# A clip's mean square from the variance of its centred rows, and one ScalarE table load less per turn

### What does this kernel compute?

```python
def _layernorm(x, axis=-1, eps=1e-05):
    m = jnp.mean(x, axis=axis, keepdims=True)
    v = jnp.var(x, axis=axis, keepdims=True)
    return (x - m) / jnp.sqrt(v + eps)
...
def _forward(x, norm_w, W_in, ...):
    r = x
    rms = jnp.sqrt(jnp.mean(x * x, axis=-1, keepdims=True) + EPS)   # EPS = 1e-06
    xn = x / rms * norm_w
    xz = xn @ W_in
    xs, z = jnp.split(xz, 2, axis=-1)
    ...  # convolution over time, silu, state-space scan, gelu branch on xn
    return r + y
...
h = _L0_tok_ref(x, ...)                        # stages A and B
h = h + _L0_attn_ref(_layernorm(h, axis=-1), ...)   # stage C
h = h + _L0_ffn_ref(_layernorm(h, axis=-1), ...)    # routing and experts
```

### Which lines change?

The second variance product of the block and its square are gone. From the variance v of the centred rows ScalarE now makes two factors: 1/sqrt(v + 1e-5) as before, and 1/sqrt(v (1 + 1e-6) + 1e-11), which is 1/sqrt(v + 1e-5) times the root mean square norm's factor, up to rounding. Both are applied to the centred rows in PSUM bank 6 by VectorE. The two halves of the projection have changed places: the time steps' half and the gelu branch use bank 7, the gate's half bank 6, which is free once `u` is read. The table load of each turn ahead of the scaled copy is gone, and one load stands before the first turn instead.

```diff
@@ -126,7 +126,7 @@
         sb_row = sb("sb_row", [128, E])
         neg_a = sb("neg_a", [128, 1])
         eps5 = sb("eps5", [128, 1])
-        eps6 = sb("eps6", [128, 1])
+        eps11 = sb("eps11", [128, 1])
         ones = sb("ones", [128, 1])
         f2_bc = sb("f2_bc", [128, 1])
 
@@ -298,7 +298,7 @@
                 made(pool.tensor_copy(causal16[:, :], causal[:, 0:LC]))
                 made(pool.memset(ones16[:, :], 1.0))
                 made(pool.memset(eps5[:, :], 1e-5))
-                made(pool.memset(eps6[:, :], 1e-6))
+                made(pool.memset(eps11[:, :], 1e-11))
                 made(pool.memset(ones[:, :], 1.0))
                 made(pool.iota(tiebreak[:, :], pattern=[[-1, E]], base=E, channel_multiplier=0,
                                allow_small_or_imprecise_dtypes=True))
@@ -516,7 +516,7 @@
     sw_t, sb_row, neg_a, slots_d, s_empty = (v[n] for n in ("sw_t", "sb_row", "neg_a", "slots_d", "s_empty"))
     causal, causal16, ones16, tiebreak, ones = (v[n] for n in ("causal", "causal16", "ones16", "tiebreak", "ones"))
     place_t, place_d, x, out, col, sem = (v[n] for n in ("place_t", "place_d", "x", "out", "col", "sem"))
-    eps5, eps6 = v["eps5"], v["eps6"]
+    eps5, eps11 = v["eps5"], v["eps11"]
 
     def sb(name, shape, dt=F32):
         return part.enter_context(nc.sbuf_tensor(name, shape, dt))
@@ -912,15 +912,17 @@
                     product(6, center[:, :], hn[:, :], "c_center")
 
             def c_variance(c, k):
-                pe.wait_ge(sC["c_squared"], 3 * c + k + 1)
-                if k == 2:
+                pe.wait_ge(sC["c_squared"], 2 * c + k + 1)
+                if k == 1:
                     pe.wait_ge(sC["hn_copied"], c + 1)
                 product(7, mean[:, :], csq[:, :], "c_var")
 
             def project(c):
                 pe.wait_ge(sC["xn_ready"], c + 1)
-                product(6, w_in[:, 0:128], xn[:, :], "xs_done")
-                product(7, w_in[:, 128:256], xn[:, :], "z_proj")
+                pe.wait_ge(sC["c_rstd"], 3 * c + 2)
+                product(7, w_in[:, 0:128], xn[:, :], "xs_done")
+                pe.wait_ge(sC["u_ready"], c + 1)
+                product(6, w_in[:, 128:256], xn[:, :], "z_proj")
 
             def c_widen(c, k):
 
@@ -928,7 +930,7 @@
                     pe.wait_ge(sC["xp_ready"], c + 1)
                 else:
                     pe.wait_ge(sC["g_ready"], 2 * c + 1)
-                product(6, ffn1[:, 128 * k:128 * k + 128], xn[:, :], "g_done")
+                product(7, ffn1[:, 128 * k:128 * k + 128], xn[:, :], "g_done")
 
             def time_steps(c):
                 pe.wait_ge(sC["g_ready"], 2 * c + 2)
@@ -1006,7 +1008,6 @@
                 if Bb: center1(b)
                 if A: mean_out(a)
                 if A: gather(a)
-                if C: c_variance(c, 1)
                 if Bb: variance(b, 1)
                 if A: scores(a, 0)
                 if C: project(c)
@@ -1037,7 +1038,7 @@
                 if C: turn_hn(c)
                 if C: c_center(c, 1)
                 if A: turned_scores(a, 4)
-                if C: c_variance(c, 2)
+                if C: c_variance(c, 1)
                 if A: turned_scores(a, 5)
                 if C: logits(c)
                 if A: attend(a)
@@ -1123,31 +1124,34 @@
 
 
             def c_square(c, k):
-                if k == 1:
-                    act.wait_ge(sC["u_ready"], c + 1)
-                    act.activation(csq[:, :], u[:, :], ACT.Square).then_inc(sC["c_squared"], 1)
-                else:
-                    act.wait_ge(sC["c_center"], 2 * c + 1 + k // 2)
-                    act.activation(csq[:, :], ps[:, 6, 0:T], ACT.Square).then_inc(sC["c_squared"], 1)
-
-            def c_deviation(c, k, steps):
-                act.wait_ge(sC["c_var"], 3 * c + k + 1)
-                act.activation(csq[:, :], ps[:, 7, 0:T], ACT.Ln, bias=(eps6 if k == 1 else eps5)[:, 0:1])\
+                act.wait_ge(sC["c_center"], 2 * c + k + 1)
+                act.activation(csq[:, :], ps[:, 6, 0:T], ACT.Square).then_inc(sC["c_squared"], 1)
+
+            def block_scale(c, steps):
+
+                act.wait_ge(sC["c_var"], 2 * c + 1)
+                act.activation(xn[:, :], ps[:, 7, 0:T], ACT.Ln, bias=eps11[:, 0:1], scale=1.0 + 1e-6)\
                    .then_inc(sC["c_act"], 1)
                 act.wait_ge(sC["c_act"], steps.next())
+                act.activation(xn[:, :], xn[:, :], ACT.Exp, scale=-0.5).then_inc(sC["c_rstd"], 1)
+
+            def c_deviation(c, k, steps):
+                act.wait_ge(sC["c_var"], 2 * c + k + 1)
+                act.activation(csq[:, :], ps[:, 7, 0:T], ACT.Ln, bias=eps5[:, 0:1]).then_inc(sC["c_act"], 1)
+                act.wait_ge(sC["c_act"], steps.next())
                 act.activation(csq[:, :], csq[:, :], ACT.Exp, scale=-0.5).then_inc(sC["c_rstd"], 1)
 
             def filter_in(c):
                 act.wait_ge(sC["xs_done"], c + 1)
-                act.activation(xp[:, 3:T + 3], ps[:, 6, 0:T], ACT.Copy).then_inc(sC["xp_ready"], 1)
+                act.activation(xp[:, 3:T + 3], ps[:, 7, 0:T], ACT.Copy).then_inc(sC["xp_ready"], 1)
 
             def gates(c):
                 act.preload_act_table_set("gelu_and_others")
                 for k in range(2):
                     act.wait_ge(sC["g_done"], 2 * c + k + 1)
-                    act.activation(g[:, k, :], ps[:, 6, 0:T], ACT.Gelu).then_inc(sC["g_ready"], 1)
+                    act.activation(g[:, k, :], ps[:, 7, 0:T], ACT.Gelu).then_inc(sC["g_ready"], 1)
                 act.wait_ge(sC["z_proj"], c + 1)
-                act.activation(sz, ps[:, 7, 0:T], ACT.Tanh, scale=0.5).then_inc(sC["th_z"], 1)
+                act.activation(sz, ps[:, 6, 0:T], ACT.Tanh, scale=0.5).then_inc(sC["th_z"], 1)
                 act.wait_ge(sC["c_ready"], c + 1)
                 act.activation(xs, c_[:, :], ACT.Tanh, scale=0.5).then_inc(sC["th_c"], 1)
                 act.preload_act_table_set("natural_log_exp_and_others")
@@ -1209,10 +1213,9 @@
                 csteps = Steps(c, 3) if C else None
                 if A: copy_keys(a)
                 if A: copy_queries(a)
+                if C: block_scale(c, csteps)
                 if C: c_deviation(c, 0, csteps)
                 if Bb: squares(b, 1)
-                if C: c_square(c, 1)
-                if C: c_deviation(c, 1, csteps)
                 if Bb: deviation(b, 1, bsteps)
                 if C: filter_in(c)
                 if Bb: rectify(b, 0)
@@ -1227,16 +1230,15 @@
                 if A: copy_max_rows(a)
                 if C: decays(c)
                 if A: exps(a, 0)
-                act.preload_act_table_set("natural_log_exp_and_others")
                 if C: copy_scaled(c)
                 if A: exps(a, 1)
                 if A: exps(a, 2)
                 if Bb: deviation(b, 2, bsteps)
                 if A: exps(a, 3)
                 if C: copy_hn(c)
-                if C: c_square(c, 2)
+                if C: c_square(c, 1)
                 if A: exps(a, 4)
-                if C: c_deviation(c, 2, csteps)
+                if C: c_deviation(c, 1, csteps)
                 if A: exps(a, 5)
                 if C: route_exp(c)
                 if A: copy_attended(a)
@@ -1249,6 +1251,7 @@
                     if steps:
                         steps.end()
 
+            act.preload_act_table_set("natural_log_exp_and_others")
             copy_x(0)
             turns(turn, act)
 
@@ -1384,12 +1387,12 @@
 
 
             def c_normed(c):
+                dve.wait_ge(sC["c_rstd"], 3 * c + 2)
+                dve.tensor_tensor(u[:, :], ps[:, 6, 0:T], csq[:, :], ALU.mult).then_inc(sC["u_ready"], 1)
+
+            def block_in(c):
                 dve.wait_ge(sC["c_rstd"], 3 * c + 1)
-                dve.tensor_tensor(u[:, :], ps[:, 6, 0:T], csq[:, :], ALU.mult).then_inc(sC["u_ready"], 1)
-
-            def c_normed2(c):
-                dve.wait_ge(sC["c_rstd"], 3 * c + 2)
-                dve.scalar_tensor_tensor(out=xn[:, :], in0=u[:, :], scalar=col("norm_w"), in1=csq[:, :],
+                dve.scalar_tensor_tensor(out=xn[:, :], in0=ps[:, 6, 0:T], scalar=col("norm_w"), in1=xn[:, :],
                                          op0=ALU.mult, op1=ALU.mult).then_inc(sC["xn_ready"], 1)
 
             def depthwise(c, steps):
@@ -1412,7 +1415,7 @@
                 dve.wait_ge(sC["th_z"], c + 1)
                 dve.tensor_scalar(sz, sz, 0.5, 0.5, ALU.mult, ALU.add).then_inc(sC["c_dve"], 1)
                 dve.wait_ge(sC["c_dve"], steps.next())
-                dve.tensor_tensor(sz, sz, ps[:, 7, 0:T], ALU.mult).then_inc(sC["sz_ready"], 1)
+                dve.tensor_tensor(sz, sz, ps[:, 6, 0:T], ALU.mult).then_inc(sC["sz_ready"], 1)
                 dve.wait_ge(sC["th_c"], c + 1)
                 dve.tensor_scalar(xs, xs, 0.5, 0.5, ALU.mult, ALU.add).then_inc(sC["c_dve"], 1)
                 dve.wait_ge(sC["c_dve"], steps.next())
@@ -1593,10 +1596,10 @@
                 asteps = Steps(a, 11, before=2) if A else None
```

(18 more changed lines are left out.)

### What did one profiled run look like?

The page is one execution under the profiler, slowest core; times in us unless marked ns, Lnnn a source line. Parts: engine busy times, 40 slices in busy tenths (PEclk is TensorE's granted clock), DMA queues, the critical chain, the costliest instruction groups (busy, mean ns, idle before and its releaser), DMA issues. The chain is left out here.

```text
span 2884.0 us, 46674 instructions
## 1 busy us (share of the span) xinstructions
PE 2387.9 (83%) x16840; PEld 1351.9 (47%) x16840; DVE 1674.9 (58%) x3340; ACT 1315.1 (46%) x1913; POOL 1566.8 (54%) x1874
## 2 busy tenths in 40 slices
PE   6635899989999999999999999999999999986452
PEld 3322455555555555555555555555555555543341
DVE  0552366666666666666666666666666666664111
ACT  3311355555555554555555555555555555553110
POOL 1017456666666666566665666656656656400377
PEclk9865899999999999999999999999999999996655
DMA  3490111111111111111111111111111111100550
GB/s 98 124 242 9 31 31 40 38 38 38 38 38 38 38 38 38 37 37 37 37 36 36 36 36 35 35 34 34 34 34 34 34 34 34 29 5 4 136 128 12
DMA packets 138275, 134.90 MB, mean 47 GB/s; under 512 B 15842, under 2 KB 133014, under 8 KB 136311
## 3 DMA queue, kind: packets, MB, share of 16 engines
q1 hardware_dynamic: 121846, 123.42, 16.4%
q0 software_dynamic: 16384, 10.90, 1.6%
HBM read 100.91 MB, written 42.85 MB: 50 GB/s over the span
## 5 line engine op out<-in xcount | busy, mean ns | idle before, releaser
L674 POOL TENSOR_SCALAR pick<-kept_iota,place 125x150 f32<-125x150 f32 x1536 | 1273.1, 847 | 73.6 <-PE ps L774 53.6
L704 POOL DMA_INDIRECT slots<-rows,slot x96 | 116.8, 1217 | 918.9 <-DVE slot L1577 820.4
L1300 DVE TENSOR_REDUCE nmax<-ps 100x4 f32<-100x1500 f32 x192 | 329.5, 1716 | 67.9 <-PE ps L789 64.3
L1083 ACT ACTIVATE probt<-ps 125x1200 f32<-125x1200 f32 x192 | 224.8, 1171 | 98.4 <-PE ps L812 94.0
L875 PE MATMUL ps<-cen,f1w 128*128 128x375 f32 x512 | 218.4, 554 | 31.4 <-ACT ff L1115 21.1
L809 PE MATMUL ps<-bq,kt 32*125 32x300 f32 x1536 | 175.2, 530 | 42.1 <-ACT probt L1083 24.7
L1115 ACT ACTIVATE ff<-ps,vec 128x750 f32<-128x750 f32 x128 | 113.4, 886 | 176.0 <-PE ps L875 172.4
L789 PE MATMUL ps<-kt,bq 32*100 32x375 f32 x1536 | 176.6, 530 | 15.3 <-DVE nmax L1300 11.4
L884 PE MATMUL ps<-ff,f2c 128*128 128x375 f32 x512 | 171.7, 477 | 0.0
L875 PEld LDWEIGHTS ps<-cen,f1w 128*128 128x128 f32 x512 | 100.6, 211 | 142.4 <-ACT ff L1115 61.3
L1725 POOL DMA_INDIRECT out<-done,ids x128 | 127.6, 997 | 58.6 <-issue 35.6
(11 more groups left out here) (286 smaller groups left out, 4663.1 us busy)
## 6 DMA issues: line engine op xcount, KB each, us to landing
spread<-place_scratch SPq DMA_DIRECT2D x64, 585.9 KB
spread<-place_scratch SPq DMA_DIRECT2D x64, 293.0 KB
slots<-empty SPq DMA_DIRECT2D x1, 15600.0 KB, 64.9
held<-slots SPq DMA_DIRECT2D x16, 975.0 KB
p_xin<-in_x SPq DMA_DIRECT2D x32, 375.0 KB
xin<-in_x SPq DMA_DIRECT2D x32, 375.0 KB
out<-rows SPq DMA_DIRECT2D x32, 187.5 KB
out<-done,ids POOLq DMA_INDIRECT x128, 2.3
```

Of the source, the lines that this page charges most:

```text
L674: last = pool.tensor_scalar(pick[:, c, KTOP * h:KTOP * h + KTOP], kept_iota[0:LC, :], place[:, c, h:h + 1], None, ALU.is_equal)
L704: pool.indirect_dma_start(out=slots_d[:, :], out_offset=bass.IndirectOffsetOnAxis(ap=slot[:, k:k + 1], axis=0), in_=rows[:, k, :], in_offs ...
L1083: act.activation(probt[:, c, :, :], ps[0:LC, 0:NP, 0:PQ], ACT.Exp).then_inc(sA["prob_ready"], 1)
L1300: dve.tensor_reduce(nmax[:, n, m, :], ps[0:QC, 0:NP, 0:LH], AX.X, ALU.max, negate=True)\
```

### How long did it take before?

| | |
|---|---|
| time, median of 3 runs | 2883.42 us (2883.32 to 2885.07) |
| profiled execution: time / span | 2885.77 us / 2884.0 us |
| busy, PE / PEld | 2387.9 us (83%) / 1351.9 us (47%) |
| busy, DVE / ACT / POOL | 1674.9 (58%) / 1315.1 (46%) / 1566.8 us (54%) |
| PE busy, 1200 to 1800 us | 547.88 of 600 us, granted clock 0.95 |
| granted clock in one turn: 1436.00 to 1439.90 us | 1.00 |
| 1439.90 to 1442.00 us | 0.59 |
| 1442.00 to 1444.00 us | 0.58 |
| 1444.00 to 1448.00 us | 1.00 |

### What did the forecast say?

The prediction took the kernel to be bound, where the change acts, by TensorE's in-order stream: 21.9 + 3.4 + 1.5 = 26.8 us off 2883.4 gives 2856.6, so 2857 us, range 2848 to 2869 us.

### Faster or slower?

Run time went down by 1.5%.

The changed kernel takes 2838.95 us (median of 4 runs, 2836.20 to 2843.25), against 2883.37 us before (4 runs, 2878.33 to 2885.07). The ratio is 0.985, with a 95% interval from 0.9833 to 0.9868: 44.4 us gone. The forecast was 2857 us with a range from 2848 to 2869, so the gain is far larger than forecast.

What follows compares the result with a forecast made beforehand.

Steps and rivals of the forecast that it cites:

- TensorE's stream, 0.73 us a turn: Steady turn, gather to layer norm's variance: without the second variance product everything behind it starts 0.73 us earlier, and this is kept.
- The clock: Risk: shorter stream moves or lengthens each turn's lower-clock stretch; 0.2 us net loss in 32 turns gives 2890 us; slower: 0.03.
- the saving of one turn: Full turns: the 0.73 us saved on TensorE's stream, taken for 30 full turns, gives 21.9 us.
- The table load: Steady turn, ahead of the scaled copy: dropping it is worth nothing; it ends at 1442.50, TensorE releases the copy at 1443.16.
- ScalarE's longer chain ahead of the squares: Risk of no gain or loss: it holds TensorE back after the gather, with a margin of only 0.67 us.
- The end of the pipeline: Last turn, serial, first variance to projection: about 2.2 us instead of 5.8, so about 3.4 us go.
- the turns with fewer stages: The two turns with fewer stages beside the last turn: 1.5 us gained together.

### Why the prediction had the direction right and the size wrong

The main cause of the 44 us is the one product less in TensorE's stream. With that product alone put back into the changed kernel, its output unused, the kernel took 2884.03 us, 0.9996 of the kernel before (interval 0.9987 to 1.0006). The shares of the single edits do not add up, though: the table load put back alone made the changed kernel some 11 us slower too (2849.89 us). The product's own length in the stream accounts for a bit less than half of the gain. Most of the rest goes with less time at the lower clock, 160.4 us instead of 221.9 in the 29 turns between the third and the last store of the block queries.

**TensorE's stream, 0.73 us a turn: the mechanism was right, the size slightly high.** The prediction read off the start of the layer norm's variance that 0.73 us would go. It came 0.74 us earlier. Two steps on, at the score products, 0.64 us were left, and about that was kept to the end of the turn: turns with their only low stretch, of 3.4 us, at the same place are 72.70 us long before and 72.07 us after, and the other kinds that both kernels have differ by 0.59 to 0.65 us. With 0.65 us for each of these 29 turns this gives 18.9 us (with 0.59 it would be 17.1), of 37.5 us that they lost together. Of the other 5.1 us between the two profiled executions, 1.5 lie ahead of the 29 turns and 3.5 behind them.

**The clock: the step that failed.** The prediction multiplied the saving of one turn by 30, and so took every turn to be alike and put a gain by the clock at nothing. It named the clock only as a risk of loss. In the kernel before, the turns were 72.6 to 74.8 us long with the same work, and the length goes with the clock: 8 of 29 turns had 3.4 us at half clock, 15 had 10.2 us. In the changed kernel these are 18 and 7, and the time at the lower clock fell from 221.9 to 160.4 us. The turns' remaining 37.5 - 18.9 = 18.6 us are put down to that, 0.30 us for each of 61.5 us. Nearly all that the prediction had read of full turns, the fall of the clock at 1440 us included, lies in the turn from 1408.04 to 1480.79 us, one of the shortest kind.

That the lower clock costs time and is not only a companion of long turns was shown by filling three places where TensorE waits with eleven spare products a turn. The kernel before then took 2837.84 us instead of 2885.8, and the changed kernel 2820.88 us instead of 2838.95, although both did more work. Ahead of the fall 11 us into a turn TensorE had been busy 2.02 of 3.90 us; filled, it was busy 3.55 of 3.90, and the granted clock stayed at 1.00. The Trainium skill says in "TensorE: Matmul & The Clock Gate", section "What's actually happening", that the clock gate is set by how busy TensorE has been recently. The filled kernels agree with it; but in the unfilled kernel before, TensorE was busy the same 2.02 of 3.90 us at that place of the next turn too, and there the clock stayed at 1.00, so how busy it was there does not tell by itself which turns are hit.

Which turns are hit is sensitive to small shifts. With the spare products in both, the kernel before had 41.0 us at the lower clock in the 29 turns and the changed one 85.3 us; the change was then worth 17.0 us only. The clock's share of a change is therefore not a property of the change. Why the shorter turn of the changed kernel meets fewer low stretches has not been settled: that the product takes them away and brings them back is shown, by what rule is not. It is not chance, though. In the changed kernel the same eight turns follow each other again and again, from 372.41, 952.67, 1532.92 and 2113.16 us on, 580.25 us apart, and each time the low stretches lie within 0.3 us of the same places of the turn. This looks as if the turns drifted against something with a beat of its own, so that their length decides which of them are hit; no run tests it. The same section of the Trainium skill calls the watch on TensorE "free-running", so that it does not start anew with the kernel. The runs do not contradict that: equal turns of one kernel, with the same 2.02 us of work in 3.90 us, have the lower clock behind it in some cases and not in others.

**The table load: right for the turn that was read, and not in general.** The prediction said that the load ends before TensorE releases the copy behind it. Taken out of the kernel before by itself, it changed nothing (2884.46 against 2884.58 us, ratio 1.000, interval 0.9991 to 1.001), and put back into the changed kernel it left turns with their one low stretch at that place as they were (72.08 and 72.07 us). But this rests on TensorE being slow just there. In filled turns at full clock throughout, the transposes were done at 1417.37 us, the load ended at 1418.09, and the copy started at 1418.10. Without the load such turns took 71.17 us instead of 71.58. So the load is worth 0.41 us at full clock and nothing at half clock, and all 29 turns of the kernel before and 25 of the 29 of the changed one had the lower clock there. Putting it back into the changed kernel still made the whole 2849.89 us in place of 2838.95 (medians); the two profiled executions are 6.6 us apart, and their 29 turns 7.3 us, with 30.7 us more at the lower clock. One turn, with its only low stretch elsewhere, paid for the load directly (72.13 us instead of 71.75); the rest is the sensitivity above. The Trainium skill gives 1283 ns for a table load ("ScalarE: Activation LUTs", section "What ACT_TABLE_LOAD costs"), and the trace has the same 1.28 us; the drain of about 1380 ns that the section adds to it does not show here, since the copy starts 0.01 us behind the load.

**ScalarE's shorter work is worth nothing by itself.** With the product put back, but square and table load still gone, ScalarE was busy 1058.40 us in the turns instead of 1113.16, and the kernel took as long as before.

**ScalarE's longer chain ahead of the squares**, the risk that the prediction named, did not bite: in the turn read, ScalarE's centred copy, the last thing that TensorE needs for the layer norm's variance, ends at 1458.06 us, and TensorE starts that variance only at 1458.99.

**The end of the pipeline.** In the last turn the way from the variance to the projection is 2.28 us instead of 5.77, 3.5 us less where 3.4 were forecast. (The forecast's own terms, 5.8 less 2.2 us, give 3.6 and not 3.4.) The further 1.5 us that were put down to the turns with fewer stages did not show at the end: all that lies behind the last store of the block queries became 3.54 us shorter, hardly more than the last turn alone. No run separates this remainder.

### What carries over to other kernels?

Before you multiply the saving of one turn by the number of turns, compare several turns: if their lengths differ with equal work, sort them by granted clock and give each kind its own size. A change of half a microsecond a turn can move the clock's share by as much as its own length, in either direction, so judge its direct worth by turns with equal low stretches at equal places, and leave room in the range for the rest. Whether something is hidden behind TensorE has to be asked at full clock as well: what is hidden only because TensorE is slow there comes out once the clock stays up.

### What did the runs show of the hardware beyond that?

Eleven products of 128 columns a turn that compute nothing made the kernel before 48 us faster (2837.84 against 2885.8 us), more than the change itself did. And the price of the low clock depends on where it falls. In the changed kernel, next to a turn with one 3.4 us stretch from 31 us on (72.07 us), one more from 11 us on makes the turn 0.16 us longer (72.23), and a third from 48 us on makes it 1.55 us longer still (73.78). In the filled changed kernel the first 3.4 us, from about 45 us on, cost 1.33 us (70.53 to 71.86).
